# Sorting stage of a hybrid transformer: first loads reordered, one semaphore for each use

## The edit

The loads of the first two groups and of the weights go out in another order, and the one semaphore for eight weights becomes five: one each for `ident`, `wo`, `n1w` and `graw`, and one for the three small arrays of the routing. `before` moves to `consts`. The waits move to where the arrays are used: TensorE first waits for `ident` alone, and the waits of VectorE for the routing arrays and `consts` move to round 3. ScalarE and VectorE also handle the heads of group 0 ahead of the split of `wo` and `graw` into high and low parts.

```diff
@@ -1357,7 +1357,8 @@
         sa_ps, wo_ps, x_ps = ps("sa_ps", [P, CH, G]), ps("wo_ps", [P, 2, G]), ps("x_ps", [P, CH, G])
         gate_ps, count_ps = ps("gate", [P, 64]), ps("count", [P, 64])
 
-        weights_in, consts = sem("weights_in"), sem("consts")
+        ident_in, wo_in, n1w_in, graw_in = sem("ident_in"), sem("wo_in"), sem("n1w_in"), sem("graw_in")
+        route_in, consts = sem("route_in"), sem("consts")
         sa_in, src_in = [sem("sa_in0"), sem("sa_in1")], [sem("src_in0"), sem("src_in1")]
         x_in, rows_out = [sem(f"x_in{i}") for i in range(NR)], [sem(f"rows_out{i}") for i in range(NR)]
         hi_set, lo_set, sa_turned, sh_ready, sl_ready = sem("hi_set"), sem("lo_set"), sem("sa_turned"), sem("sh_ready"), sem("sl_ready")
@@ -1366,7 +1367,6 @@
         gate_made, lgT_ready, lg_turned, gate_chain, gexp = sem("gate_made"), sem("lgT_ready"), sem("lg_turned"), sem("gate_chain"), sem("gexp")
         row_set, marked, counted, placed = sem("row_set"), sem("marked"), sem("counted"), sem("placed")
         split_found, spare_set, spare_out = sem("split_found"), sem("spare_set"), sem("spare_out")
-        NW = 8
         MARKS = 1 + K4
         block = ph.ctx.enter_context(nc.Block())
 
@@ -1378,11 +1378,12 @@
 
         @block.sync
         def _(sp):
-            def load(g):
-
+            def load_heads(g):
                 if g >= 2:
                     sp.wait_ge(sa_turned, g - 1)
                 sp.dma_start(sa[:, g % 2], group_view(heads_d, g)).then_inc(sa_in[g % 2], 16)
+
+            def load_rows(g):
                 if g >= 2:
                     sp.wait_ge(y_ready, 2 * (g - 1))
                 sp.dma_start(src4[:, g % 2], group_view(src_d, g)).then_inc(src_in[g % 2], 16)
@@ -1390,18 +1391,22 @@
                     sp.wait_ge(rows_out[g % NR], g // NR * K4 * 16)
                 sp.dma_start(row[:, g % NR, :, C:2 * C], group_view(x_d, g)).then_inc(x_in[g % NR], 16)
 
-            sp.dma_start(ident[:, :], w["ident"]).then_inc(weights_in, 16)
-            load(0)
-            for dst, a in ((wo, w["wo"].rearrange("(h p) f -> p h f", p=P)), (n1w, w["n1w"].broadcast_to([P, C])),
-                           (graw, w["wgate"]), (gbias[:, 0:2], w["gbias"].broadcast_to([P, 2])),
-                           (gbias[:, 2:10], w["ebias"].broadcast_to([P, 8])),
-                           (lower, w["lower4"].broadcast_to([P, EG * EG])), (before, w["before"])):
-                sp.dma_start(dst[:], a).then_inc(weights_in, 16)
-            load(1)
-            for dst, a in ((ids, w["ids"]), (back, w["back"]), (starts, w["starts"])):
+            load_heads(0)
+            sp.dma_start(ident[:, :], w["ident"]).then_inc(ident_in, 16)
+            sp.dma_start(wo[:, :, :], w["wo"].rearrange("(h p) f -> p h f", p=P)).then_inc(wo_in, 16)
+            load_rows(0)
+            sp.dma_start(n1w[:, :], w["n1w"].broadcast_to([P, C])).then_inc(n1w_in, 16)
+            sp.dma_start(graw[:, :, :], w["wgate"]).then_inc(graw_in, 16)
+            load_heads(1)
+            for dst, a in ((gbias[:, 0:2], w["gbias"].broadcast_to([P, 2])), (gbias[:, 2:10], w["ebias"].broadcast_to([P, 8])),
+                           (lower, w["lower4"].broadcast_to([P, EG * EG]))):
+                sp.dma_start(dst[:], a).then_inc(route_in, 16)
+            load_rows(1)
+            for dst, a in ((before, w["before"]), (ids, w["ids"]), (back, w["back"]), (starts, w["starts"])):
                 sp.dma_start(dst[:], a).then_inc(consts, 16)
             for g in range(2, NG):
-                load(g)
+                load_heads(g)
+                load_rows(g)
             for i, s in enumerate(rows_out):
                 sp.wait_ge(s, (NG - i + NR - 1) // NR * K4 * 16)
             sp.wait_ge(spare_out, 16)
@@ -1435,7 +1440,7 @@
 
             def step(r, known):
                 if r == 2:
-                    pool.wait_ge(weights_in, NW * 16)
+                    pool.wait_ge(n1w_in, 16)
                 if known(r - 2):
                     weigh(r - 2)
                 if known(r - 1):
@@ -1499,15 +1504,16 @@
             def step(r, known):
                 if known(r - 2):
                     scale(r - 2)
-                if r == 0:
-                    act.wait_ge(weights_in, NW * 16)
-                    nc.scalar.copy(woh[:, :, :], wo[:, :, :]).then_inc(hi_set, 1)
-                    nc.scalar.copy(gwh[:, :, :], graw[:, :, :]).then_inc(hi_set, 1)
                 if known(r - 3):
                     logits(r - 3)
                     group_exponentials(r - 3)
                 if known(r):
                     turned_heads(r)
+                if r == 0:
+                    act.wait_ge(wo_in, 16)
+                    nc.scalar.copy(woh[:, :, :], wo[:, :, :]).then_inc(hi_set, 1)
+                    act.wait_ge(graw_in, 16)
+                    nc.scalar.copy(gwh[:, :, :], graw[:, :, :]).then_inc(hi_set, 1)
                 if known(r - 1):
                     squares(r - 1)
                 if known(r - 3):
@@ -1620,19 +1626,18 @@
                 link.close()
 
             def step(r, known):
-                if r == 0:
-                    dve.wait_ge(weights_in, NW * 16)
-                    for n, (raw, hi, lo) in enumerate(((wo, woh, wol), (graw, gwh, gwl))):
-                        dve.wait_ge(hi_set, n + 1)
-                        nc.vector.tensor_tensor(lo[:, :, :], raw[:, :, :], hi[:, :, :].bitcast(F32), ALU.subtract).then_inc(lo_set, 1)
-                    dve.wait_ge(consts, 3 * 16)
-                    dve.wait_ge(spare_set, 4)
                 if known(r - 1):
                     add_source(r - 1)
+                if r == 3:
+                    dve.wait_ge(route_in, 3 * 16)
                 routing = route(r - 3) if known(r - 3) else iter(())
                 next(routing, None)
                 if known(r):
                     low_heads(r)
+                if r == 0:
+                    for n, (raw, hi, lo) in enumerate(((wo, woh, wol), (graw, gwh, gwl))):
+                        dve.wait_ge(hi_set, n + 1)
+                        nc.vector.tensor_tensor(lo[:, :, :], raw[:, :, :], hi[:, :, :].bitcast(F32), ALU.subtract).then_inc(lo_set, 1)
                 next(routing, None)
                 if known(r - 1):
                     mean_square(r - 1)
@@ -1640,6 +1645,9 @@
                 if known(r - 2):
                     low_rows(r - 2)
                 next(routing, None)
+                if r == 3:
+                    dve.wait_ge(consts, 4 * 16)
+                    dve.wait_ge(spare_set, 4)
                 if known(r - 3):
                     fill_rows(r - 3)
                 if known(r - 4):
@@ -1661,7 +1669,7 @@
             def turn_heads(g):
 
                 if g == 0:
-                    pe.wait_ge(weights_in, NW * 16)
+                    pe.wait_ge(ident_in, 16)
                 pe.wait_ge(sa_in[g % 2], (g // 2 + 1) * 16)
                 if g:
                     pe.wait_ge(sl_ready, g * CH)
@@ -1717,6 +1725,8 @@
             def count(g):
 
                 t = slice(g * K4, (g + 1) * K4)
+                if g == 0:
+                    pe.wait_ge(consts, 4 * 16)
                 pe.wait_ge(marked, (g + 1) * MARKS)
                 if g:
                     pe.wait_ge(placed, 2 * g)
```

## What the kernel has to compute

```python
sa = jnp.einsum('bhqk,bhkd->bhqd', attn, v)
sa = sa.transpose(0, 2, 1, 3).reshape(Bb, Tt, C) @ Wo
x = _rmsnorm(src + sa, norm1_w)
flat = x.reshape(S, C)
g_probs = jax.nn.softmax(flat @ Wg_gate + group_bias, -1)
g_idx = jnp.argmax(g_probs, axis=-1)
e_logits = flat @ We_gate + expert_bias
in_group = e_group[None, :] == g_idx[:, None]
e_probs = jax.nn.softmax(jnp.where(in_group, e_logits, -jnp.inf), -1)
p_expert = e_probs * jnp.take_along_axis(g_probs, g_idx[:, None], axis=1)
topv, topi = jax.lax.top_k(p_expert, TOPK)
```

## Baseline

| what | value |
|---|---|
| median time | 2398.34 us (2394.54 to 2575.33 over 3 runs) |
| profiled execution | 2399.37 us, span 2397.5 us on its slowest core |
| spans of the 8 cores | 2385.7 to 2397.5 us |
| TensorE busy | 2094.3 us (87%) |
| VectorE busy | 1556.6 us (65%) |
| ScalarE busy | 997.0 us (42%) |
| GpSimd busy | 635.4 us (27%) |
| first load of the sorting phase issued | 1164.03 us |
| first TensorE work of the phase | 1180.81 us |

### Its profile

One profiled execution on the slowest core, in us unless ns is written; L12 is line 12 of the kernel. 1 busy time (PEld: TensorE's weight loads), 2 busy tenths in 40 slices (PEclk: granted clock), 3 DMA queues, 4 the chain that ended last, 5 costly groups with the idle time before them and its releaser, 6 DMA issues. The chain is left out here.

```text
span 2397.5 us, 31227 instructions; the slowest of 8 cores (2385.7 to 2397.5 us)
## 1 busy us (share of the span) xinstructions
PE 2094.3 (87%) x11010; PEld 1458.3 (61%) x11010; DVE 1556.6 (65%) x3290; ACT 997.0 (42%) x1512; POOL 635.4 (27%) x586
## 2 busy tenths in 40 slices
PE   6898869999999999999473899999957999659968
PEld 5787735555555555554262788888945778444446
DVE  5887668888888888887175354544425776457633
ACT  3444416666666666666352222222212222015720
POOL 3456731111100000000045142423325543024310
PEclk9999959999999999999785899999977999767989
DMA  4035963333422422421343110101022000154310
GB/s 119 8 87 152 222 132 62 69 66 72 77 39 40 85 37 37 71 37 19 107 155 126 43 41 21 41 21 41 8 79 70 23 27 9 46 145 113 78 46 9
DMA packets 100270, 160.60 MB, mean 67 GB/s; under 512 B 13492, under 2 KB 67892, under 8 KB 99478
## 3 DMA queue, kind: packets, MB, share of 16 engines
q1 hardware_dynamic: 92150, 131.87, 24.8%
q0 software_dynamic: 7968, 26.75, 3.5%
HBM read 103.98 MB, written 54.01 MB: 66 GB/s over the span
## 5 line engine op out<-in xcount | busy, mean ns | idle before, releaser
L1161 DVE TENSOR_REDUCE f_fa_pm<-f_fa_ring 128x1 f32<-128x512 f32 x1152 | 727.5, 682 | 143.7 <-PE f_fa_ring L1240 141.9
L1132 ACT ACTIVATE f_fa_probs<-f_fa_score 128x1024 f32<-128x1024 f32 (+1 forms) x640 | 566.6, 936 | 391.1 <-PE f_fa_score L1258 390.8
L1240 PE MATMUL f_fa_ring<-f_fa_ks,f_fa_qs 96*128 96x512 f32 x1152 | 482.7, 459 | 44.2 <-DMA f_fa_ks<-ffn_qk 44.2
L1240 PEld LDWEIGHTS f_fa_ring<-f_fa_ks,f_fa_qs 96*128 96x128 f32 x1152 | 210.3, 195 | 336.9 <-DVE f_fa_pm L1161 248.9
L1258 PE MATMUL f_fa_score<-f_fa_qs,f_fa_ks 98*128 98x512 f32 x1152 | 368.6, 402 | 1.8 <-DMA f_fa_qs<-f_fa_nlo 1.8
L1271 PE MATMUL f_fa_acc<-f_fa_probs,f_fa_va 128*32 128x512 f32 (+1 forms) x2560 | 315.8, 565 | 0.9 <-ACT f_fa_probs L1132 0.9
L1258 PEld LDWEIGHTS f_fa_score<-f_fa_qs,f_fa_ks 98*128 98x128 f32 x1152 | 219.5, 192 | 59.2 <-ACT f_fa_probs L1132 12.8
L1090 POOL COPY f_fa_va<-f_fa_values 128x256 f32<-128x256 f32 x40 | 15.7, 395 | 669.4 <-PE f_fa_acc L1271 647.7
L1271 PEld LDWEIGHTS f_fa_acc<-f_fa_probs,f_fa_va 128*32 128x32 f32 x2560 | 50.6, 108 | 116.6 <-issue 92.6
L1887 DVE SCALAR_TENSOR_TENSOR fe_acc<-fe_ex,fe_row,fe_acc 128x256 f32<-128x256 f32 x132 | 63.9, 484 | 86.6 <-PE fe_ex L1962 83.3
L1806 POOL TENSOR_TENSOR fe_hl<-fe_v,fe_hh 128x384 fp32r<-128x384 f32 x88 | 88.9, 1016 | 106.0 <-ACT fe_hh L1845 105.8
(11 more groups left out here) (442 smaller groups left out, 4224.2 us busy)
## 6 DMA issues: line engine op xcount, KB each, us to landing
f_fa_ks<-ffn_qk SPq DMA_DIRECT2D x160, 128.0 KB, 5.9
f_fa_qs<-ffn_qk SPq DMA_DIRECT2D x128, 128.0 KB, 4.2
f_fa_raw<-w POOLq DMA_DIRECT2D x20, 512.0 KB, 4.0
fe_row<-sorted_rows SPq DMA_DIRECT2D x11, 780.0 KB, 4.4
ffn_qk<-fr_hi SPq DMA_DIRECT2D x32, 256.0 KB, 4.4
ffn_qk<-fr_lo SPq DMA_DIRECT2D x32, 256.0 KB, 5.5
f_fa_values<-ffn_values SPq DMA_DIRECT2D x5, 1024.0 KB, 7.7
fr_x<-x SPq DMA_DIRECT2D x8, 512.0 KB, 10.1
```

Of the source, the lines that this page charges most:

```text
L1132: nc.scalar.activation(probs[(2 * k + h) % 4][:, :], score[h][:, :], ACT.Exp, scale=SCALE).then_inc(exp_done, 1)
L1161: nc.vector.tensor_reduce(pm[:, j // 2 % 2, j // 4, j % 2:j % 2 + 1], bank(x)[:, :], AX.X, ALU.max).then_inc(ring_read, 1)
L1240: nc.tensor.matmul(bank(x)[:, :], qs[u % NB][0:R, h, p * P:(p + 1) * P], ks[u % NB][0:R, h, half * G:(half + 1) * G], start=True, stop=Tru ...
```

## Expected

The prediction took the sorting phase's first microseconds to be bound by nothing but loads. Its terms, 9.8 + 1.9 = 11.7 us, taken from 2398.3 us gave 2386.6 us, in a range of 2380.5 to 2394.0.

## Measured

Faster: a run takes 0.52% less time than it did.

| | before | after |
|---|---|---|
| median time | 2401.38 us (20 runs) | 2390.01 us (20 runs) |
| ratio after / before | | 0.9948, interval 0.9932 to 0.9963 |
| profiled span, slowest core | 2397.5 us | 2387.7 us |
| mean span of the 8 cores | 2390.5 us | 2379.1 us |

The medians are those of the comparison, which has more runs than the time known before. They take in all 20 runs of each kernel, while the ratio leaves out the slow runs, in which the cores of a die ran longer at a lower granted clock. The kernel became 11.4 us faster by the medians, and 12.5 us by the ratio (0.0052 of 2401.38), with 8.9 to 16.3 us as its interval.

The account below looks back on a forecast made before the run.

Parts of the forecast that it names:

- two waits on the path: Start of the sorting phase: TensorE idle 23.70 us until `before` lands, then VectorE waiting 3.64 us for `starts`; both go.
- The first term: Start of the sorting phase: heads of group 0 arrive at about 1171.0, so their turning starts 9.8 us earlier.
- The second term: VectorE before the first product: low heads start 2.6 us earlier, less 0.69 us for splitting `wo`, leaving 1.9 us.
- the lead would last to the end: Later rounds follow the first product, 11.7 us earlier, and all behind the sorting phase's closing barrier moves too.
- the second group's rows: Sorting phase loads, behind three tiny ones: if two rounds each wait 6.25 us, 12.5 us are lost, time about 2399 us.

## Looking back

### Why the prediction was right

The main cause: the sorting phase's first work waited for arrays that it does not use. TensorE and ScalarE stood until the last of eight weights had landed, and VectorE then until the last of three constants. With a wait for each use, the first product came 11.4 us sooner (mean of 8 cores, 20.55 to 9.17 us after the first load), and the phase became 11.35 us shorter; the kernel's time went from 2401.38 to 2390.01 us. With the new order of loads but the old joint waits, the product came at 22.3 us and the ratio was 1.0018 (0.9994 to 1.0041): no gain. With the old order of loads and the new waits, the phase became 8.4 us shorter of the 11.35, and the ratio was 0.9965 (0.9942 to 0.9988). So by the length of the phase the waits, together with the new order of work on ScalarE and VectorE, carry about three quarters; the new order of loads adds the rest, once the waits are split. In the time of the whole kernel this share is not settled, since the interval of this ratio overlaps that of the whole change (0.9932 to 0.9963).

Point by point:

- The prediction named two waits on the path, for a weight used rounds later and for a constant used at the end. Both were there: in the kernel before, TensorE was released by `before` on all 8 cores, and VectorE's low heads by `starts`. Moving only the wait for the constants (and a wait for memsets that had long ended) cut the distance from the first turning to the first product from 6.80 to 4.06 us.
- The first term, 9.8 us for the earlier turning, was mis-sized on the core that it was read from. It took 7.0 us as the landing of the heads, the median of the phase's eight head loads. The first of them, at the head of the queue, landed sooner: TensorE began 4.1 us after the first load, with `ident` landed as well. Counting from the first load, the turning on that core moved up by 12.6 us (16.78 to 4.15). Against this, that core's old wait of 16.8 us was the longest of the eight, whose mean was 13.75. The two errors of about 3 us have opposite signs, so it is luck that the mean over the cores, 9.1 us, lies near the 9.8.
- The second term, 1.9 us for the constants less the split of `wo` that now follows the low heads, measured 2.24 us as a mean (6.80 to 4.56 us from turning to product), and 2.0 us on the core that it was read from.
- That the lead would last to the end held: the first product gained 11.38 us, the last scatter 11.39 us, and the rest of the program changed by 0.1 us as a mean over the cores.
- The prediction feared that the second group's rows, now behind three small loads, would come late and eat the gain. They did not. The premise was off as well: in the kernel before, these rows had stood behind the same three loads and behind `before` too. SyncE's longest stall on an issue of the second group fell from 6.25 to 1.98 us on the slowest core, and no engine on any core waited for that group's rows. What did come late was that group's heads, on two of the 8 cores, by 0.45 and 0.83 us.
- The forecast time, 2386.6 us, is 3.4 us below the measured one. 3.0 us of that is the starting point: the time before was 2398.34 us as the median of 3 runs, and 2401.38 us in the comparison.

The shared semaphore is why TensorE and ScalarE could not start sooner. The Trainium skill, page "DMA: Bandwidth & Descriptors", section "Queues, rings and completion order", states that "completion is **not FIFO per issuing engine**". The changed kernel's trace agrees: the first `gbias` load was issued 3.2 us after `graw` (1171.27 against 1168.09) and landed 0.4 us before it (1171.27 + 5.5 against 1168.09 + 9.1). A wait for the full count over several loads ends with the slowest of them: with the new order of loads under the old joint wait, `ident` had landed 13 us before TensorE could start.

### What to carry to other kernels

At the start of a phase, ask of each engine's first wait which array its first instruction reads; if the trace names another array as the releaser, split the semaphore there first, and then put the loads in the order of use. Under a joint wait the order of loads counts only through the last of them: here the new order under the old wait gained nothing (ratio 1.0018), because it put that last one further back. Where a wait ends with a DMA, take its length over all cores, and the landing of the very load that is meant rather than the median of its kind.

### What was not expected of the hardware

On the core with the longest start of the kernel before, the loads nearly stopped for some microseconds, though more had been issued. The heads and source rows of group 1 had gone out by 1170.9 us, but from 1174 to 1177 us the 16 engines moved 5 GB/s; in the same stretch the changed kernel moved 302. The two windows, before first (stretch and us; busy us and instructions of PE, PEld, DVE, ACT, POOL; granted clock, DMA share, GB/s):

```profile
1174.00:1177.00 3.00, 0.00 (x0) 0.00 (x0) 0.00 (x0) 0.00 (x0) 0.00 (x0) 0.50 0.05 5
```

```profile
1174.00:1177.00 3.00, 3.00 (x16) 3.00 (x16) 0.00 (x0) 0.00 (x0) 0.00 (x0) 0.50 1.06 302
```

In the kernel before, nearly all packets from 1173.5 to 1177.3 us were small (DMA view of that stretch):

```profile
DMA packets 323, 0.02 MB, mean 5 GB/s; under 512 B 322, under 2 KB 322, under 8 KB 322
## 3 DMA queue, kind: packets, MB, share of 16 engines
q1 hardware_dynamic: 322, 0.01, 4.0%
```

So the small loads of the weights may have held up the large ones behind them, but this is not shown. Small packets alone do not explain it: the changed kernel moved 540 packets under 512 B among 1,556 in the same stretch of its own trace, and its packets took 97.1% of the engines' time.

It is not this core's alone. In the kernel before, three more cores had such a stretch: core 0 moved 18 GB/s from 1168.4 to 1171.4 us (465 of 494 packets under 512 B), core 3 moved 36 GB/s from 1167.1 to 1170.1, and core 4 moved 6 GB/s from 1176.0 to 1179.0. On these four cores the first turning began 15.1 us after the first load as a mean, on the other four 12.4. Nor is it gone with the change: core 0 of the changed kernel moved 24 GB/s from 1176.5 to 1178.0 us, but by then TensorE had long started. The start also varies less from core to core after the change: the first turning began 11.4 to 16.8 us after the first load before (standard deviation 2.0 us) and 4.1 to 6.1 us after it (0.7 us). Why the queue runs slow on some cores was not tried.
